# Layer 3: a key head projected and rotated once for its two query heads; three attention loops in another order

**Trace summary.** How to read it: one execution, slowest core, us unless ns; L and a number is a source line. 1 busy time by engine, 2 the same in 40 slices (tenths; PEclk the granted TensorE clock), 3 DMA queues, 4 the chain that set the end, 5 groups by cost and what they waited for, 6 DMA issues and landing times.

```text
span 1107.0 us, 15031 instructions
## 1 busy us (share of the span) xinstructions
PE 938.4 (85%) x5555; PEld 690.8 (62%) x5556; DVE 846.0 (76%) x1387; ACT 477.5 (43%) x724; POOL 227.1 (21%) x260
## 2 busy tenths in 40 slices
PE   2898887898998978798888989966677888699998
PEld 1566655786776866565556767733346665568886
DVE  7898882479999994868877699988858988664444
ACT  4334434444434443345454534334535656533332
POOL 5222212122233330001030032200001222312220
PEclk9999999899999998779989999997868998999999
DMA  6000000333334320000000433330010000023331
GB/s 245 1 1 2 1 1 1 117 119 123 115 105 139 104 86 29 1 1 1 1 1 1 128 97 100 95 138 1 0 57 1 1 1 1 30 73 115 118 113 60
DMA packets 21284, 64.31 MB, mean 58 GB/s; under 512 B 3648, under 2 KB 4672, under 8 KB 20320
## 3 DMA queue, kind: packets, MB, share of 16 engines
q1 hardware_dynamic: 21216, 63.40, 17.2%
HBM read 60.63 MB, written 2.76 MB: 57 GB/s over the span
## 4 chain that ended last, share of the span: by engine, by line
PE 43%; DVE 39%; issue 10%; ACT 7%; DMA 1%; DVEq 0%; POOL 0%; SPq 0%; ACTq 0%
PE bank L1646 8%; PE bank L1648 7%; PE bank L1647 7%; DVE wkv_y L186 4%; DVE act_lo L1993 3%; DVE wkv_y L237 3%; PE bank L598 3%; DVE bank L1979 2%; DVE wkv_y L188 2%; DVE bank L1988 2%; PE bank L572 2%; DVE act_s L842 2%; PE bank L580 2%; DVE act_s L844 1%; PE bank L681 1%
## 5 line engine op out<-in xcount | busy, mean ns | idle before, releaser
L1646 PE MATMUL bank<-h_hi,w_gu_hi 128*128 128x512 f32 x416 | 168.0, 404 | 31.7 <-DVE act_lo L1993 26.2
L1648 PE MATMUL bank<-h_lo,w_gu_hi 128*128 128x512 f32 x416 | 164.8, 396 | 0.0
L1647 PE MATMUL bank<-h_hi,w_gu_lo 128*128 128x512 f32 x416 | 164.8, 396 | 0.0
L1793 ACT ACTIVATE act_s<-bank 128x512 f32<-128x512 f32 x104 | 61.8, 597 | 230.4 <-PE bank L1648 230.3
L1979 DVE TENSOR_TENSOR bank<-bank,c_rows 128x512 f32<-128x512 f32 x94 | 65.0, 692 | 83.1 <-PE bank L1648 83.0
L1646 PEld LDWEIGHTS bank<-h_hi,w_gu_hi 128*128 128x128 f32 x416 | 79.6, 191 | 60.4 <-issue 40.1
L1910 POOL TENSOR_TENSOR w_d_lo<-w_raw,w_d_hi 128x256 fp32r<-128x256 f32 x52 | 42.1, 810 | 287.4 <-ACT w_d_hi L1787 287.4
L719 ACT ACTIVATE probs<-bank 128x1536 f32<-128x1536 f32 (+1 forms) x32 | 53.1, 1660 | 106.9 <-PE bank L630 98.4
L1648 PEld LDWEIGHTS bank<-h_lo,w_gu_hi 128*128 128x128 f32 x416 | 79.8, 192 | 17.2
L1647 PEld LDWEIGHTS bank<-h_hi,w_gu_lo 128*128 128x128 f32 x416 | 79.7, 192 | 15.5
L1905 POOL TENSOR_TENSOR w_gu_lo<-w_raw,w_gu_hi 128x512 fp32r<-128x512 f32 x52 | 72.7, 1398 | 80.0 <-ACT w_gu_hi L1782 80.0
(11 more groups left out here) (335 smaller groups left out, 1863.8 us busy)
## 6 DMA issues: line engine op xcount, KB each, us to landing
w_raw<-in_L_w SPq DMA_DIRECT2D x52, 384.0 KB, 3.1
c_rows<-c_L SPq DMA_DIRECT2D x26, 512.0 KB, 3.6
w_attn<-in_L_w_attn SPq DMA_DIRECT2D x3, 1280.0 KB, 6.0
c_rows<-c_L SPq DMA_DIRECT2D x6, 448.0 KB, 3.6
c_rows<-c_L SPq DMA_DIRECT2D x6, 384.0 KB, 3.6
c_rows<-c_L SPq DMA_DIRECT2D x6, 320.0 KB, 3.5
w_out<-in_L_w_out SPq DMA_DIRECT2D x3, 512.0 KB, 7.3
c_rows<-c_L SPq DMA_DIRECT2D x6, 256.0 KB, 3.8
```

The source lines that it names most:

```text
L1646: pe.matmul(o, w_hi, r_hi, start=start, stop=False)
L1647: pe.matmul(o, w_lo, r_hi, start=False, stop=False)
L1648: return pe.matmul(o, w_hi, r_lo, start=False, stop=stop)
L1793: act.activation(act_s[:, half, :], bank[2 * half][:, :], ACT.Silu).then_inc(self.silu, 1)
```

**Starting point.**

- median of 3 runs: 1104.59 us (1099.92 to 1109.98)
- profiled execution, its own time: 1109.45 us
- its span in the trace: 1107.0 us
- busy: PE, DVE, ACT, POOL: 85%, 76%, 43%, 21%

**Computes.**

```
q = (X @ Wq)   16 heads of 32
k = (X @ Wk)    8 heads of 32;  v = (X @ Wv)  8 heads of 32
q = q * cos + rotate_half(q) * sin;   k = k * cos + rotate_half(k) * sin
k = repeat(k, 2, heads);   v = repeat(v, 2, heads)
att = 50 * tanh((q k^T / 16) / 50);  causal mask;  softmax;  y = att v;  y @ Wo
```

**Patch.** Layer 3: the keys are projected once for each of the 8 heads, that is as two groups and not four, so a sequence has 3 projections, copies and rotations and not 4. `at(n)` puts the keys into slots 4 and 5 (n = 0), queries 0 and 1 into slots 0 and 1 (n = 1), queries 2 and 3 into 2 and 3 (n = 2). Query head j of group g must now meet key head j of group 4 + g // 2, so group 0 takes query heads 0, 2, 4, 6, group 1 takes 1, 3, 5, 7, and so on. The loads of the weights do this regrouping: the one load of `w_attn` becomes 13, of which 12 bring pieces of 32 columns, and the one of `w_out` becomes 16 of 32 rows each. Semaphore counts follow. In all three attention classes some steps change places.

```diff
 CausalAttention (layer 0)
   pe:   self.scores_t_pe(pe, b, 1)
+        self.turn_pe(pe, b, 2)
         self.mix_pe(pe, b, 0)
-        self.turn_pe(pe, b, 2)
...
         self.scores_t_pe(pe, b, 2)
+        if b: self.out_pe(pe, b - 1)
         self.mix_pe(pe, b, 1)
-        if b: self.out_pe(pe, b - 1)
   act:
+        self.units_exp_act(act, b, 0)
         if b: self.exp_act(act, b - 1, 3)
         self.scale_act(act, b, 0, 0)
         self.scale_act(act, b, 0, 1)
-        self.units_exp_act(act, b, 0)
...
   dve:  self.max_dve(dve, b, 5)
+        if b: self.norm_dve(dve, b - 1, 0)
         self.made_dve(dve, b, 0)
-        if b: self.norm_dve(dve, b - 1, 0)
 OpenAttention (layer 1)
   pe:   self.scores_pe(pe, b, 1)
+        self.scores_pe(pe, b, 2)
         if b: self.mix_pe(pe, b - 1, 3)
-        self.scores_pe(pe, b, 2)
...
         self.scores_t_pe(pe, b, 1)
+        self.scores_pe(pe, b, 6)
         if b: self.spread_pe(pe, b - 1, 0)
         self.mix_pe(pe, b, 0)
-        self.scores_pe(pe, b, 6)
   act:  self.scale_act(act, b, 1, 0)
+        self.ctx_act(act, b, 0)
         self.scale_act(act, b, 1, 1)
         self.units_exp_act(act, b, 1)
-        self.ctx_act(act, b, 0)
   dve:  self.scan_dve(dve, b, 0, True, 0)
+        self.add_dve(dve, b, 0)
+        self.max_dve(dve, b, 3)
+        self.scan_dve(dve, b, 0, True, 1)
         if b == 0: self.gate_dve(dve, 2); self.gate_dve(dve, 3)
-        self.add_dve(dve, b, 0)
-        self.max_dve(dve, b, 3)
-        self.scan_dve(dve, b, 0, True, 1)
         self.values_dve(dve, b)
+        self.add_dve(dve, b, 1)
         self.max_dve(dve, b, 4)
-        self.add_dve(dve, b, 1)
 CappedAttention (layer 3)
+            def at(self, n):
+                return slice(4, 6) if n == 0 else slice(2 * n - 2, 2 * n)
   scores_pe:
-                    pe.wait_ge(c_rope, 16 * b + (8 if g == 0 else 16))
+                    pe.wait_ge(c_rope, 12 * b + (8 if g == 0 else 12))
...
-  ... pe.matmul(bank[j][:, at:at + T - q0], m[rows, GROUPS + g, k * P:k * P + P], m[rows, g, q0:T],
+  ... pe.matmul(bank[j][:, at:at + T - q0], m[rows, GROUPS + g // 2, k * P:k * P + P], m[rows, g, q0:T],
   pe:
+                    self.scores_pe(pe, b, 2)
                     if b + 1 < B:
                         self.heads_pe(pe, b + 1, 1)
-                    self.scores_pe(pe, b, 2)
...
                         self.heads_pe(pe, b + 1, 2)
-                        self.heads_pe(pe, b + 1, 3)
   act:
                     self.ctx_act(act, b, 1)
+                    self.exp_act(act, b, 3)
                     if b + 1 < B:
                         self.heads_act(act, b + 1, 2)
-                    self.exp_act(act, b, 3)
                     self.ctx_act(act, b, 2)
...
-                        self.heads_act(act, b + 1, 3)
   dve:
-                        self.rope_dve(dve, b, 3)
+                        self.rope_dve(dve, b, 2)
                     scan_dve(dve, True, 0, o)
+                    if b:
+                        self.tail_dve(dve, b - 1)
+                    scan_dve(dve, True, 1, o)
                     if b + 1 < B:
                         self.rope_dve(dve, b + 1, 0)
-                    if b:
-                        self.tail_dve(dve, b - 1)
-                    scan_dve(dve, True, 1, o)
                     den_dve(dve, o)
+                    if b + 1 < B:
+                        self.rope_dve(dve, b + 1, 1)
                     for ch in range(KC):
                         inv_dve(dve, ch, o)
-                    if b + 1 < B:
-                        self.rope_dve(dve, b + 1, 1)
-                        self.rope_dve(dve, b + 1, 2)
                     gate_out_dve(dve, o)
 SP
-            sp.dma_start(w_attn[:, :, :], io["L3_w_attn"]).then_inc(attn_w["L3"], 16)
-            sp.dma_start(w_out[:, :, :], io["L3_w_out"]).then_inc(attn_w["L3"], 16)
+            for g in range(6):
+                at, odd = (g // 2 * C, g % 2) if g < 4 else (g * C - 2 * C, 0)
+                for kc in range(KC):
+                    sp.dma_start(w_attn[:, kc, g * P:g * P + P].rearrange("p (j e) -> p j e", e=SLOT),
+                                 io["L3_w_attn"][:, kc, at:at + C].rearrange("p (j r e) -> p r j e", r=2, e=SLOT)[:, odd])
+            sp.dma_start(w_attn[:, :, 4 * C:5 * C], io["L3_w_attn"][:, :, 4 * C:5 * C])
+            for g in range(GROUPS):
+                for j in range(4):
+                    to, at = SLOT * j, SLOT * (2 * (j % 2) + g % 2)
+                    sp.dma_start(w_out[to:to + SLOT, g, :], io["L3_w_out"][at:at + SLOT, g // 2 * 2 + j // 2, :])
```

More of the change, by code:

```diff
@@ L977, in act @@
                     self.exp_act(act, b, 0)
+                    if b == 0:
+                        act.wait_ge(n_gated, self.first + 1)
                     self.inv_act(act, b, 0)
@@ L1017, in dve @@
                     self.max_dve(dve, b, 5)
-                    self.made_dve(dve, b, 0)
                     if b:
                         self.norm_dve(dve, b - 1, 0)
+                    self.made_dve(dve, b, 0)
                     self.max_dve(dve, b, 6)
@@ L1262, in heads_pe @@
                 if n == 0 and b == 1:
-                    pe.wait_ge(c_copied, 4)
+                    pe.wait_ge(c_copied, 2)
                 if n == 0 and b >= 2:
                     pe.wait_ge(c_normed, 2 * b - 2)
-                if n in (1, 3):
-                    pe.wait_ge(c_copied, 4 * b + (1 if n == 1 else 2))
+                if n == 1:
+                    pe.wait_ge(c_copied, 3 * b + 1)
                 if n == 2 and b >= 2:
@@ L1287, in scores_pe @@
                         rows = slice(SLOT * j, SLOT * j + SLOT)
-                        mm = pe.matmul(bank[j][:, at:at + T - q0], m[rows, GROUPS + g, k * P:k * P + P], m[rows, g, q0:T],
+                        mm = pe.matmul(bank[j][:, at:at + T - q0], m[rows, GROUPS + g // 2, k * P:k * P + P], m[rows, g, q0:T],
                                        start=True, stop=True, tile_position=(SLOT * j, 0))
@@ L1315, in spread_pe @@
                 pe.wait_ge(c_inv, b + 1)
+                if b < B - 1:
+                    pe.wait_ge(c_copied, 3 * (b + 1) + 3)
+                else:
+                    pe.wait_ge(c_x_done, b)
                 for half in range(2):
-                    if b < B - 1:
-                        pe.wait_ge(c_copied, 4 * (b + 1) + 3 + half)
-                    elif half == 0:
-                        pe.wait_ge(c_x_done, b)
                     for g in range(2):
@@ L1336, in pe @@
             def pe(self, pe):
-                pe.wait_ge(attn_w["L3"], 32)
+                pe.wait_ge(attn_w["L3"], 16 * 29)
                 self.values_pe(pe, 0)
-                for n in range(4):
+                for n in range(3):
                     self.heads_pe(pe, 0, n)
@@ L1371, in gate_act @@
                 else:
-                    act.wait_ge(c_proj, 4 * b)
+                    act.wait_ge(c_proj, 3 * b)
                 act.activation(hb[:, :, :], x[:, :, b * T:b * T + T], ACT.Tanh, scale=0.5).then_inc(c_tanh, 1)
             def heads_act(self, act, b, n):
-                act.wait_ge(c_proj, 4 * b + n + 1)
+                act.wait_ge(c_proj, 3 * b + n + 1)
                 if n == 0 and b >= 2:
                     act.wait_ge(c_scores, 4 * (b - 1))
-                src, pair = bank[4] if n == 2 else bank[5], self.PAIRS[n]
-                act.activation(self.qk[b % 2][:, 2 * pair:2 * pair + 2, :], src.rearrange("p (g t) -> p g t", g=2), ACT.Copy)\
+                src = bank[4] if n == 2 else bank[5]
+                act.activation(self.qk[b % 2][:, self.at(n), :], src.rearrange("p (g t) -> p g t", g=2), ACT.Copy)\
                    .then_inc(c_copied, 1)
@@ L1476, in dve @@
                 self.values_dve(dve, 0)
-                for n in range(4):
+                for n in range(3):
                     self.rope_dve(dve, 0, n)
                 for b in range(B):
-                    o = self.made + b
                     if b + 1 < B:
                         self.gate_dve(dve, b + 1)
+                    o = self.made + b
                     if b:
```

24 lines of the change are left out of this document (13 added, 11 removed).

**After the run.** New time over old: 0.989, so faster.

The changed kernel takes 1093.34 us (median of 4 runs, 1090.82 to 1094.47) beside 1103.91 us for the kernel before (4 runs): ratio 0.989, 95% interval 0.985 to 0.9931, so 7.6 to 16.6 us less. The forecast was 1090.7.

What follows compares the result with a forecast made beforehand. No one engine was taken to bound the program, but DVE to bound layer 3. Rotations 11.8, layer 0 1.3 and layer 1 0.8 sum to 13.9 us, giving 1090.7 us from 1104.59; range 1083 to 1099 (8 in 10).

Steps and rivals of the forecast that it cites:

- Rotations on DVE bound layer 3: Layer 3: DVE is nearly full, so four rotations fewer at 2.95 us each save 11.8 us.
- projections and copies that went: Layer 3: dropped PE projections and ACT copies are off the path, costed at nothing.
- Worth nothing by itself: Layer 3: putting a rotation ahead of DVE's reciprocals starts the next scores sooner but gains zero, as DVE gets no shorter.
- Rival 1: Layer 3: last mix becomes the bound through late ACT and POOL, layers 0 and 1 give nothing; 7.4 us gained; chance 0.19.
- near tie: Layer 3: last mix done 21.7 us after first scan, reciprocal due at 21.8 or 20.7; zero loss taken, 3.0 us at worst.
- Spread: Layer 3: PE's spread of the reciprocal may change clock; zero taken, 3.2 us gained at best, 1.6 lost at worst.
- Loads: Layer 3 weights: 29 DMAs on SP in place of 2 arrive well before PE needs them; zero cost.
- Rival 4: Layer 3 weights come late because the 29 loads go one after another, making the kernel slower, 1179 us; chance 0.04.
- Layer 0: Layer 0: DVE's tail waits less for the output projection, net about 0.45 us in each of three sequences, 1.3 us.
- rival 2: Layer 0: ACT's new order makes the mask late and stalls PE at the mix, costing 12.3 us, 1103.0 us; chance 0.09.
- Layer 1: Layer 1: reordered gate multiplications and additions shorten DVE's waits, 0.8 us together; 2 us lost at worst.
- The sum: Whole kernel: 11.8 + 1.3 + 0.8 = 13.9 us saved, 1104.59 to 1090.7 us.

Runs made afterwards that it cites:

- 4: Changed kernel with a fourth rotation per sequence put back on DVE alone, into scratch, behind the reciprocals; ratio 1.0016 to the kernel before.
- 1: The keys alone: kernel before with only the shared keys and their loads, all orders as before; ratio 0.9912 to the kernel before.
- 5: Changed kernel with only the rotation of queries 0 and 1 moved back behind the reciprocals; ratio 0.9912 to the kernel before.
- 10: Changed kernel with layer 1's old order, and layer 3's first two forward scans and feed-forward gate multiplication in DVE's spread waits; 1085.83 us, ratio 0.9803.
- 7: Changed kernel with layer 3's first two forward scans of a sequence placed in DVE's wait for the spread; ratio 0.9883 to the kernel before.

**Why the prediction was right, and where it was not.**

*Rotations on DVE bound layer 3: right.* The stage fell by 12.1 us for 11.8 foretold, and one rotation a sequence, put back on DVE alone, cost 10.9 us by its own records (4). But the 12.1 are made up otherwise than I had it, and that they come so near to 11.8 is in part luck. In the stretch, DVE's busy time fell by 9.2 us only (106.58 to 97.43): 12.45 us of rotations went, and other instructions, L235 above all (see the end), took 3.3 longer. Its idle time fell by 4.8: 2.1 at the spreads, 1.5 where it waits for copied heads (3.3 to 1.8), 0.8 at the values. Whether the projections and copies that went, which I costed at nothing, have a part in the last two, or the clock has, is open. At the end of the stage 1.9 us were lost again, because PE ran the last spread and projection slower (2.61 and 6.01 us for 1.99 and 3.72).

*"Worth nothing by itself": the step that failed.* I said this of the rotation put ahead of the reciprocals. With four rotations the new order shows no gain (4); with three it is false: without the move the last mix comes late, DVE waits 7.5 to 8.8 us for it in three sequences (1, 5), and the keys alone bring 7.4 us in the stage for 12.1. Rival 1 named the wait, the last mix as the bound, but by way of ACT and POOL, and that its price, 7.4, is what the keys alone brought is luck. The rows of 1 show the mix held up on PE, behind scores that wait 3.52 us for DVE's rotation, and the trace of the kernel before had such a wait, 1.82 us, just ahead of the mix that I read. I had written that the move "lets the next scores start sooner" and did not ask what stands behind those scores. The near tie that I worked out for tanh, exponential and mask holds for the order with the move, where the mix in sequence 2 does wait for the mask, 0.2 us, and ends 21.05 us after the first scan (21.7 in my working), 0.2 us ahead of the reciprocal.

*Spread: inside the range.* The waits for it fell from 6.8 to 4.7 us over the stretch, where I took zero and kept 3.2 as the good end; the 1.9 us lost at the last one nearly undo that. By the Trainium skill (TensorE: Matmul & The Clock Gate, "HAM oscillation — how this bites in real kernels") idle stretches throw the array back to the lower clock; the runs agree only in part, as 10 and 1 above show.

*Loads: right.* 29 issues took 14.6 us, about 0.5 each where I had bounded them by 1.35, and landed in 1.9 to 3.2 us (median by load), so one did not wait for the landing of another; twice as many changed nothing that PE waits for. Rival 4 falls.

*Layer 0: right in size, a little low; the terms were others.* 1.7 to 1.8 us at like clock for 1.3. DVE's two terms leave 0.2 us a sequence where I had 0.45; the shorter wait of PE's turn, which the sum did not have, goes with the measured 0.56. No mix there waits for POOL that did not before, so rival 2 did not happen.

*Layer 1: 0.8 us that no run shows.* At 0.88, the one granted clock of the loop that both orders show, they take the same 146.0 us; the traces at other clocks leave room for a little. The 1.7 us by which its start was quicker are PE's clock over unchanged work (7.36 us at a granted clock of 1.00 for 9.03 at 0.81, from the first gate to the first maximum); in 4 and 7, which have the new order too, it takes 9.0 us.

*The sum.* 13.9 foretold; by stages 12.1 and 1.7, about 13.8; by the medians 10.6, with an interval of 7.6 to 16.6. The forecast lay 2.6 us too low, well inside it.

**What to carry to other kernels.**

When work leaves the bounding engine, follow the next wait through every queue it passes: here it led from DVE's reciprocal to the last mix, to the scores ahead of it on PE, and back to a rotation that DVE itself ran too late, so that order and saving were worth 12 us together and 7 without the order. A wait of the bounding engine (1.29 us for the spread) is room for any instruction of its own that needs nothing of what it waits for. Effects of a microsecond are read from one stage's marks in many traces and set beside the granted clock, since a loop in unchanged order took 143.9 us at a granted clock of 0.91 and 146.0 at 0.88.

**What the runs showed of the hardware.**

A DVE instruction became slower where the new order brought it beside POOL's work. The lower bound on the gates' denominator (L235) took 0.43 us in layer 3 before (mean of four), and 0.74 to 1.51 after, 2.2 us more in all. Timeline of the changed kernel, and then of the keys alone, where POOL starts behind it:

```profile
874.29 1.67 POOL L1519 TENSOR_SCALAR_AFFINE_SELECT probs<-probs 128x512 f32<-128x512 f32 x2 [8.03 <-ACT probs L1395]
875.93 1.72 POOL L266 TENSOR_TENSOR wkv_num<-wkv_num,wkv_y 128x512 f32<-128x512 f32 x1
...
876.43 1.51 DVE L235 TENSOR_SCALAR wkv_y<-wkv_y 128x512 f32<-128x512 f32 x1
```

```profile
876.83 0.43 DVE L235 TENSOR_SCALAR wkv_y<-wkv_y 128x512 f32<-128x512 f32 x1
...
877.37 1.22 POOL L1519 TENSOR_SCALAR_AFFINE_SELECT probs<-probs 128x512 f32<-128x512 f32 x2 [7.57 <-ACT probs L1395]
```

By the Trainium skill (SBUF — State Buffer, "Who interferes with whom") DVE and GpSimd share a pair of ports, and an instruction of this kind on DVE can be held off while GpSimd has them. The rows agree, 0.43 us alone and 1.51 beside, where it ends 0.3 us after POOL's (877.94 and 877.65); no experiment took POOL's work away to show it.
